# Rotary tables of a transformer layer: cosines computed from half-angle sines on all rows, and two loads moved to later points

**Trace summary.** How to read it: one execution, slowest core, us unless ns; L and a number is a source line. 1 busy time by engine, 2 the same in 40 slices (tenths; PEclk the granted TensorE clock), 3 DMA queues, 4 the chain that set the end, 5 groups by cost and what they waited for, 6 DMA issues and landing times.

```text
span 964.7 us, 15485 instructions; the slowest of 8 cores (958.0 to 964.7 us)
## 1 busy us (share of the span) xinstructions
PE 889.2 (92%) x6494; PEld 448.0 (46%) x6494; DVE 440.8 (46%) x757; ACT 455.2 (47%) x573; POOL 78.6 (8%) x162
## 2 busy tenths in 40 slices
PE   1778889899999999887999999999999999999997
PEld 1455445454645464444444444444444444444443
DVE  3576577676757766766222222100143333433333
ACT  4862778788888888788333333333100000000000
POOL 1332021010101002210000000000000000000000
PEclk9999999999999999968999999999999999999999
DMA  9861977786766855420788777975745524532210
GB/s 232 224 118 38 258 207 200 219 189 194 210 200 185 237 184 199 146 88 26 261 293 263 258 251 246 275 191 184 195 147 151 142 90 129 146 116 89 77 55 33
DMA packets 90021, 167.44 MB, mean 174 GB/s; under 512 B 8176, under 2 KB 44800, under 8 KB 89856
## 3 DMA queue, kind: packets, MB, share of 16 engines
q1 hardware_dynamic: 77168, 148.03, 49.1%
q0 software_dynamic: 12784, 18.43, 10.3%
HBM read 130.31 MB, written 35.66 MB: 172 GB/s over the span
## 4 chain that ended last, share of the span: by engine, by line
PE 72%; DVE 10%; ACT 9%; DMA 6%; issue 2%; POOL 0%; SPq 0%; DVEq 0%; POOLq 0%
PE ps L1197 23%; PE ps L1235 23%; ACT pb L647 7%; PE ps L1024 6%; PE ps L1214 6%; PE ps L1130 5%; PE ps L1149 4%; PE ps L983 4%; DMA swp<-raw 3%; DMA xbuf<-x 2%; DVE raw L759 1%; DVE dqo L749 1%; ACT xnb L608 1%; DMA dqs<-fc_scales 1%; DVE pb L876 1%
## 5 line engine op out<-in xcount | busy, mean ns | idle before, releaser
L647 ACT ACTIVATE pb<-ps,negub 128x1024 bf16<-128x1024 f32 (+1 forms) x320 | 295.1, 982 | 68.9 <-PE ps L1130 66.5
L1197 PE MATMUL ps<-xn,w1t 128*128 128x512 bf16 x1024 | 223.8, 379 | 0.0
L667 ACT ACTIVATE yst<-ps,b 128x512 bf16<-128x512 f32 x128 | 88.0, 687 | 140.4 <-PE ps L1197 140.4
L1197 PEld LDWEIGHTS ps<-xn,w1t 128*128 128x128 bf16 x1024 | 99.5, 98 | 116.8
L673 ACT ACTIVATE tf<-tf 128x512 f32<-128x512 f32 x32 | 20.1, 629 | 257.8 <-DVE tf L953 257.8
L1024 PE MATMUL ps<-xn,wqk 128*128 128x512 bf16 x448 | 118.6, 383 | 1.2 <-DVE nm L783 0.7
L1149 PE MATMUL ps<-v_tm,pb 128*128 128x65 bf16 x2176 | 101.6, 197 | 16.2 <-DVE o_all L892 8.8
L1235 PE MATMUL ps<-w2a,ybuf 128*128 128x512 bf16 x512 | 115.7, 379 | 0.0
L1149 PEld LDWEIGHTS ps<-v_tm,pb 128*128 128x128 bf16 x2176 | 88.3, 99 | 57.8 <-issue 31.5
L1235 PE MATMUL ps<-w2b,ybuf 128*128 128x512 bf16 x500 | 113.1, 379 | 0.0
L1130 PE MATMUL ps<-qk,qk 64*128 64x512 bf16 (+3 forms) x640 | 102.9, 368 | 10.8 <-ACT pb L647 8.7
(11 more groups left out here) (100 smaller groups left out, 550.3 us busy)
## 6 DMA issues: line engine op xcount, KB each, us to landing
dqi<-fc_q SPq DMA_DIRECT2D x64, 512.0 KB, 5.4
dqs<-fc_scales SPq DMA_DIRECT2D x64, 512.0 KB, 6.2
y_spill<-yst SPq DMA_DIRECT2D x32, 512.0 KB, 3.5
ybuf<-y_spill SPq DMA_DIRECT2D x7, 2048.0 KB, 13.1
w_deq<-dqo SPq DMA_DIRECT2D x40, 256.0 KB, 3.0
xbuf<-x SPq DMA_DIRECT2D x16, 512.0 KB, 7.5
w1t<-w_deq SPq DMA_DIRECT2D x32, 256.0 KB, 4.9
xt<-x SPq DMA_DIRECT2D x16, 512.0 KB, 4.1
```

Source lines behind the costliest of these rows:

```text
L647: w.at(e.activation(fap(pbuf[n_done % 6], [[512, 2], [1, n]], offset=off), fap(ps[i], [[512, 2], [1, n]], offset=off), AF.Exp, bias=bias, ...
L667: w.at(e.activation(yst[f % 3][:, 512 * tg:512 * (tg + 1)], ring[n % 4], AF.Silu, bias=b1[:, f:f + 1]), s_fc1, n + 1).then_inc(s_silu, 1)
L1197: last = e.matmul(ring[n % 4], w1t[f % 4][:, 128 * fc:128 * (fc + 1)], xn[:, S * fc + 512 * tg:S * fc + 512 * (tg + 1)], start=(fc == 0), ...
```

**Old kernel.**

| what | before |
|---|---|
| time, median of 3 runs | 963.95 us (963.5 to 966.42) |
| the profiled execution's own time | 966.21 us |
| its span on the slowest core (core 5) | 964.7 us (958.0 to 964.7 over the cores) |
| busy share of PE / ACT / DVE / POOL | 92% / 47% / 46% / 8% |
| PE busy in 30 to 40, 50 to 60, 80 to 90 us | 6.81, 7.96, 9.44 us of 10 |
| DVE busy in the same stretches | 5.33, 9.69, 4.44 us of 10 |
| ACT busy in the same stretches | 8.57, 8.02, 1.26 us of 10 |

**Computes.**

```python
xn = layernorm(x)
q, k, v = xn @ Wq, xn @ Wk, xn @ Wv             # heads of 64
q, k = rope(q), rope(k)                          # t*cos + rotate(t)*sin, angles = outer(pos, inv_freq)
s = causal_softmax(q @ k.T / 8) @ v @ Wo
h = layernorm(xn) * gamma + beta
y = silu(h @ w1 + fc1_bias)                      # w1, w2 = (q_int32 - 128) * scales
g = silu(xn + 0.5 * (y @ w2 + fc2_bias))
out = x + s * g
```

**Patch.** ACT now takes the sine of half the angle and the sine of the angle on all 128 rows; the first goes to a table in f32, the second straight into `sin_t`. DVE makes the cosines as 1 - 2 sin²(angle/2), in two halves of 1024 positions, in tile steps 8 and 9. The eight transfers are gone. The angles come in 128 rows instead of 96. The bias of fc2, spread to 128 rows, is loaded at attention step 100 instead of tile step 10, and halved before the output stage instead of at the end of the front. GpSimd issues the weights of the second pair of heads and the second quarter of the value weights in tile step 15 instead of 12.

```diff
-                if t == 12:
-                    w.wait_ge(d_x[12 % 8], 32)
+                if t == 15:
+                    w.wait_ge(d_x[14 % 8], 32)
                     load_wv(1)
                     load_wqk(1)
-                if t == 6:
-                    w.wait_ge(s_sin, 1)
-                    for r in range(0, 128, 32):
-                        k = 32 if r % 64 == 0 else 64
-                        e.dma_start(out=cos_t[r:r + 32, :], in_=wave[0:32, :]).then_inc(d_wave, 16)
-                        e.dma_start(out=sin_t[r:r + 32, :], in_=wave[k:k + 32, :]).then_inc(d_wave, 16)
...
                 if t == 6:
                     w.wait_ge(d_ang, 16)
-                    e.activation(wave[0:96, :], ang[0:96, :], AF.Sin).then_inc(s_sin, 1)
+                    e.activation(hsin[:], ang[:], AF.Sin, scale=0.5).then_inc(s_sin2, 1)
+                    e.activation(sin_t[:], ang[:], AF.Sin).then_inc(s_sin, 1)
...
+            def cosines(lo, hi, n):
+                w.at(e.tensor_mul(hsin[:, lo:hi], hsin[:, lo:hi], hsin[:, lo:hi]), s_sin2, 1).then_inc(s_tab, 1)
+                w.at(e.tensor_scalar(cos_t[:, lo:hi], hsin[:, lo:hi], -2.0, 1.0, ALU.mult, ALU.add), s_tab, n).then_inc(s_tab, 1)
...
             for t in range(NT + 3):
                 if t < NT:
                     stats(t)
                 if 1 <= t <= NT:
                     norm(t - 1)
+                if t == 8:
+                    cosines(0, S // 2, 1)
+                elif t == 9:
+                    cosines(S // 2, S, 3)
                 for what, a, b in plan.front[t]:
...
-            e.tensor_scalar_mul(b2h[:], b2h[:], 0.5)
...
+                if s == 100:
+                    e.dma_start(out=b2h[:], in_=bass.AP(b2_d, 0, [[0, 128], [1, D]])).then_inc(d_b2, 16)
...
+            w.wait_ge(d_b2, 16)
+            e.tensor_scalar_mul(b2h[:], b2h[:], 0.5).then_inc(s_tab, 1)
+            w.wait_ge(s_tab, 5)
...
-        angles=np.concatenate([wrap(ang + np.pi / 2), -s, s], axis=0),
+        angles=np.concatenate([-s, s, -s, s], axis=0),
```

More of the change, by code:

```diff
@@ L240, in build_nc @@
     b2_d = nc.dram_tensor("fc2_bias", [D], F32, kind="ExternalInput")
-    ang_d = nc.dram_tensor("angles", [96, S], F32, kind="ExternalInput")
+    ang_d = nc.dram_tensor("angles", [128, S], F32, kind="ExternalInput")
     idn_d = nc.dram_tensor("ident", [128, 128], F32, kind="ExternalInput")
@@ L325, in build_nc @@
     ang = at("ang_sb", S, F32, RG)
-    wave = at("wave_sb", S, BF16, RG + 8192)
+    hsin = at("hsin_sb", S, F32, RG + 8192)
     g2_rep = at("g2_rep", S, BF16, RG)
@@ L373, in build_nc @@
         ring = [ps[i][:, 512 * j:512 * (j + 1)] for i in (0, 1) for j in (0, 1)]
-        d_x, d_idn, d_msk, d_const, d_ang, d_wave = sems("d_x", 8), sem("d_idn"), sem("d_msk"), sem("d_const"), sem("d_ang"), sem("d_wave")
+        d_x, d_idn, d_msk, d_const, d_ang, d_idf, d_b2 = sems("d_x", 8), sem("d_idn"), sem("d_msk"), sem("d_const"), sem("d_ang"), sem("d_idf"), sem("d_b2")
         d_wqk, d_wv, d_swp, d_swp0, d_swp7 = sems("d_wqk", 2), sems("d_wv", 4), sems("d_swp", 2), sems("d_swp0", 4), sems("d_swp7", 4)
@@ L379, in build_nc @@
         d_xt, d_out = sems("d_xt", 2), sems("d_out", 2)
-        s_set = sem("s_set")
+        s_set, s_sin2, s_tab = sem("s_set"), sem("s_sin2"), sem("s_tab")
         s_bn, s_ag, s_lnv, s_r1, s_nb, s_xnb, s_T, s_xn = (sem(n) for n in ("s_bn", "s_ag", "s_lnv", "s_r1", "s_nb", "s_xnb", "s_T", "s_xn"))
@@ L404, in dq_load @@
                     w.wait_ge(s_T, NT)
-                    w.wait_ge(d_wave, 128)
+                    w.wait_ge(s_tab, 4)
                 elif k < N_ATT:
@@ L447, in sync_prog @@
                 load_x(t)
-            e.dma_start(out=ang[0:96, :], in_=ang_d[:]).then_inc(d_ang, 16)
+            e.dma_start(out=ang[:], in_=ang_d[:]).then_inc(d_ang, 16)
             for t in range(1, NT):
@@ L452, in sync_prog @@
                 if t == 10:
-                    for dst, src in ((idn_f, idn_d[:]), (gam, gam_d[:]), (bet, bet_d[:]), (b1, b1_d[:]),
-                                     (b2h, bass.AP(b2_d, 0, [[0, 128], [1, D]]))):
+                    e.dma_start(out=idn_f[:], in_=idn_d[:]).then_inc(d_idf, 16)
+                    for dst, src in ((gam, gam_d[:]), (bet, bet_d[:]), (b1, b1_d[:])):
                         e.dma_start(out=dst[:], in_=src).then_inc(d_const, 16)
@@ L665, in scalar_prog @@
                         w.wait_ge(d_yout[f % 3], 16 * (f // 3))
-                    w.wait_ge(d_const, 80)
+                    w.wait_ge(d_const, 48)
                     w.at(e.activation(yst[f % 3][:, 512 * tg:512 * (tg + 1)], ring[n % 4], AF.Silu, bias=b1[:, f:f + 1]),
@@ L711, in rope0 @@
                 w.wait_ge(d_swp0[tg], 128)
-                w.wait_ge(d_wave, 128)
+                w.wait_ge(s_sin, 1)
+                w.wait_ge(s_tab, 4)
                 products(512 * tg, 512 * (tg + 1), qb[0], s_cos0, tg, s_rope0)
+            def cosines(lo, hi, n):
+                w.at(e.tensor_mul(hsin[:, lo:hi], hsin[:, lo:hi], hsin[:, lo:hi]), s_sin2, 1).then_inc(s_tab, 1)
+                w.at(e.tensor_scalar(cos_t[:, lo:hi], hsin[:, lo:hi], -2.0, 1.0, ALU.mult, ALU.add), s_tab, n).then_inc(s_tab, 1)
             for t in range(NT + 3):
@@ L1060, in rows @@
                 w.wait_ge(s_evac, use("norm", m, 1))
-                w.wait_ge(d_const, 80)
+                w.wait_ge(d_idf, 16)
                 bank_free(key, e.transpose(ps[3][0:1, 512 * b:512 * b + 128], nm[:, 0:1], idn_f[:]))
```

**Estimate beforehand.** The first 90 us were taken as bound by a tile-by-tile loop through DVE, ACT and PE, delays reaching the end in full. 1.0 + 1.9 + 0.4 + 0.4 - 0.6 = 3.1 us took 963.95 to about 967.0 us, range 962.0 to 970.5.

**After the run.** Run time went up by 0.94%.

The changed kernel took 975.51 us (median of 6 runs, 971.06 to 978.24); the kernel before, run beside it, took 965.0 us (963.5 to 967.98). The ratio is 1.0094, with a 95% interval of 1.0073 to 1.0115: the change made the kernel slower by about 9 us, with 7 to 11 us as the interval; the two medians lie 10.5 us apart. The profiled execution of the changed kernel took 974.33 us; its slowest core is core 3, with a span of 972.8 us.

The account below looks back on a forecast made before the run.

Parts of the forecast that it names:

- The loads ahead of the exchange: On GpSimd's queue in the front, weights issued later stand ahead of a key exchange DVE needs about 8 us later: 0.4 us.
- The second sine: On ACT in the front's tile loop, another Sin pass on the chain: 1.9 us more, like the first.
- a rising clock: PE's 0.83 clock in two front places rises, Sin absorbed in waits: near 960.8 us; faster by over 0.3% had 0.13.
- The larger angles: In the front, angles grow by 256 KB, delaying the tile of x the chain waits for: 1.0 us more.
- DVE's multiplications: Four DVE operations in the front, about 1.8 us per half; first hidden in a wait, second mostly absorbed: 0.4 us left.
- The halving of the bias: DVE work on the front's chain, removed there: 0.60 us saved, the only saving held certain.
- The eight transfers that went: Transfers in the front that no engine waits for: removing them frees nothing on the chain.

**Why the prediction was wrong.**

The forecast was 967.0 us, 3.1 us more than before, with a range to 970.5 us; the measured time was 975.51 us. The direction (slower, which had a chance of 0.47) and the places were right; the main step that failed is one term of the sum.

**The loads ahead of the exchange: 0.4 us allowed, about 4.6 us measured.** This is the largest single cause of the measured slowdown. GpSimd issues the second pair's weights (1 MB in bf16) and right behind them the exchange of keys for the third block. The prediction saw this, took a row of 15.9 us as the price of a crowded DMA and allowed little on a nearly idle one. That reading failed: 15.9 us was the middle of a load of 23.7 us at the kernel's start and one of 8.0 us in tile step 12. The loads that the change moved already landed after 8.0 to 10.1 us where they stood, and at the quiet place they took 8.2 to 9.8 us on the slowest core. There the exchange behind them took up to 8.4 us instead of 1.9, after about 2 us in which GpSimd issued the loads. DVE waited 2.8 to 5.4 us for it, 4.0 us in the mean over the cores. With the loads put back in step 12 the wait was gone, the first exponential of attention came 4.6 us earlier (90.8 instead of 95.4 us), and the kernel took 971.41 us, with the ratio to before down from 1.0094 to 1.0045. With the loads alone moved in the kernel before, the wait came (3.5 us in the mean) and the kernel took 972.28 us, a ratio of 1.0036. With the exchange put first and the loads behind it, the wait was gone again at 972.8 us, a ratio of 1.0046, so what costs is the place of the loads ahead of the exchange, not the late arrival of the weights. A comparison would have pointed there ahead of time: the kernel before left about 8 us from the exchange's issue to its use, no more than those loads took to land.

The Trainium skill, "DMA: Bandwidth & Descriptors", section "SWDGE vs HWDGE vs iDMA", says that GpSimd's transfers have a single queue context, and under "Two DMAs through the same engine are not ordered" that within one queue of one DMA engine the descriptors start in order, though they overlap. The trace agrees with this order: behind the weights the exchange landed after up to 8.4 us, elsewhere after the usual 1.9 us. No run separates the order in the queue from the load on the DMA engines, which the same transfers filled.

**What the wait leaves behind: about 0.6 us, not in the sum.** While DVE waited, PE ran dry, and afterwards its granted clock was 0.53 from 88 to 92 us on the slowest core, which is near the lower of its two levels, 1.2 GHz; with the exchange put first it was 1.00 from 80 to 92 us on that kernel's slowest core. From the start of the third block's products to the first exponential it took 18.4 us in the changed kernel and 17.8 us with the loads back. This makes 4.0 us of wait the 4.6 us above.

**The second sine: 1.9 us forecast, 2.3 to 2.8 us measured.** The pass did go onto the tile loop in full. But it also lengthened PE's idle time ahead of a block of 16 matmuls, from 2.2 to 3.6 us over the cores to 4.1 to 5.3 us. In the kernel before, six of eight cores ran this block at full clock, in 1.91 us; in the changed kernel none did, and it took 3.33 us in the mean against 2.23 us. One more sine pass added to the kernel before took it to 973.38 us (ratio 1.0044) and moved the last tile and the first exponential by 2.8 us, or the last tile by 2.3 us against the kernel before with only the loads moved, which has the same code up to tile step 12. The counts vary from profile to profile: that kernel ran the block slowly on four of eight cores, and the changed kernel with the exchange put first, which has both sines, ran it at full clock on two. The prediction had taken the profiled core, with 3.13 us, as typical and named a rising clock as the way to a faster kernel; the clock went the other way.

The Trainium skill, "TensorE: Matmul & The Clock Gate", section "Part 1: The HAM clock gate", says that the clock has two levels and that idleness takes it to the lower. Two stretches of the changed kernel agree, with granted clocks of 0.51 and 0.53 after PE had stood still.

**The larger angles: 1.0 us forecast, about 0.6 us seen.** The sixth tile's statistics began at 22.1 to 22.3 us in the mean over the cores in the three kernels with 96 rows of angles and at 22.7 to 22.9 us in the three with 128. The cores differ by 2 us and more among themselves, and no run had the angles alone, so this term is not well sized.

**DVE's multiplications: 0.4 us forecast, 0.5 to 1.0 us by the traces.** DVE makes the cosines in two halves, of 1.8 to 1.9 us each, where 1.8 us had been estimated. The first half fell into a wait for PE, as forecast. The second half put the next tile's statistics 1.3 to 1.5 us later; the next wait for PE took that back, as forecast. But from the twelfth tile to the last the loop lost some again: in the mean over the cores it took 14.6 to 14.8 us in the three kernels with the new cosines and 13.8 to 14.1 us in the three without. That the late statistics held up ACT's normalisation, which then held up PE, is read from the timeline only; no run had the multiplications alone.

**The halving of the bias, gone from the front: 0.6 us saved, as forecast.** From the third block's products to the first exponential took 18.4 us before and 17.8 us in the changed kernel with the loads back.

**The eight transfers that went: nothing freed, as forecast.** No wait of any engine ended on them, on any core, in the profile of the kernel before. This step held.

The sum by the start of attention's first exponential: the cosine work with the larger angles and the saved bias moved it by 3.5 us (from 87.3 to 90.8 us), and the load order by 4.6 us; together these are the 8.1 us by which attention began later. The mean span in the same two executions grew by 8.4 us, and the time of the slowest core by about 9 us by the ratio. The forecast of 3.1 us without its 0.4 us for the loads was 2.7 us, so the rest of it was short by less than 1 us; the load order is what put the result so far off.

**What to carry to other kernels.**

Moving a bulk load to a quieter time also moves it on its issuing engine's queue: list what stands behind it there, and compare its own issue time and the load's whole time to land with the slack of the first small transfer behind it. Read that landing time from the load itself: a median over an early and a late load of the same tensor hid it here. If the load must go there, issue the small transfer first; that alone took the wait away here. And price a delay in a tile loop with the clock in mind: look at all the cores before taking one core's slow or fast block as the normal case.

**What was not expected of the hardware.**

A quiet DMA made these loads little faster. In the mean over the cores the last of the three landed 10.2 us after its issue among the last loads of x, and 8.4 us after its issue with little else running. Together, on the slowest core, 1 MB of bf16 took about 11 us from the first issue (67.49 us) to the last landing (68.96 us plus 9.8).

Such loads, which change f32 to bf16, look slower than they are in GB/s, because the profile counts the bytes written: the 1.57 MB of GpSimd's queue from 60 to 90 us are the weights in bf16 (1.05 MB) and 16 exchanges (0.52 MB). Read as f32 the weights are twice that, so the 154 GB/s from 72 to 76 us stand for up to about 300 GB/s read, by an estimate from these two rows; the kernel before moved 258 GB/s from 11 to 22 us, also counted as written. Whether the reading or the change of type sets the pace is not shown.

One idle stretch of PE is paid for twice. After 5.26 us without work, 16 matmuls that take 1.91 us at full clock took 3.62 us, and after the later gap the granted clock was 0.53 for the next stretch of 4 us, although PE was busy for 3.64 us of it. The length of the idle stretch does not settle it by itself: ahead of that block of 16, PE stood idle for 3.19 us on one core of the kernel before and the block took 3.13 us, while with the exchange put first one core stood idle for 3.83 us and ran it in 1.91 us.
